# A two-layer gated cross-attention kernel: the passage between the layers and the end as single lists of calls, new orders on four engines, eleven copies moved to ScalarE

**Profiler page.** One profiled execution on the slowest core, in us unless ns is written; L12 is line 12 of the kernel. 1 busy time (PEld: TensorE's weight loads), 2 busy tenths in 40 slices (PEclk: granted clock), 3 DMA queues, 4 the chain that ended last, 5 costly groups with the idle time before them and its releaser, 6 DMA issues.

```text
span 556.1 us, 11903 instructions
## 1 busy us (share of the span) xinstructions
PE 513.3 (92%) x4206; PEld 440.6 (79%) x4206; DVE 465.6 (84%) x988; ACT 291.8 (52%) x558; POOL 171.4 (31%) x304
## 2 busy tenths in 40 slices
PE   3779898999999999999999888898999999999987
PEld 2568787898989989989889676667798888878776
DVE  3799899998888988898899989799889898968454
ACT  4767445355455545554675636662645464544522
POOL 3766633345335343344344112121111112010010
PEclk9799999999999999999999988899999999999999
DMA  8920200000000000000134110000000000000000
GB/s 278 368 82 2 76 1 1 1 2 1 2 0 0 0 0 0 0 0 0 58 87 124 58 48 1 2 2 1 11 11 2 12 1 11 2 11 2 11 11 10
DMA packets 17069, 17.92 MB, mean 32 GB/s; under 512 B 2816, under 2 KB 14208, under 8 KB 17024
## 3 DMA queue, kind: packets, MB, share of 16 engines
q1 hardware_dynamic: 16592, 16.74, 9.6%
q10 hardware_dynamic: 432, 0.59, 0.3%
HBM read 16.27 MB, written 1.05 MB: 31 GB/s over the span
## 4 chain that ended last, share of the span: by engine, by line
PE 70%; DVE 16%; issue 6%; POOL 3%; ACT 2%; DMA 1%; SPq 0%; DVEq 0%; POOLq 0%; ACTq 0%
PE bank L1914 13%; PE bank L1920 12%; PE bank L1915 11%; PE bank L1916 11%; PE bank L2017 5%; PE bank L1995 4%; PE bank L1984 4%; PE bank L2204 3%; PE bank L2187 2%; PE bank L2052 2%; PE bank L2174 2%; DMA W1raw<-in_Wv 1%; POOL rs L468 1%; DVE Mx L1402 1%; DVE ss L1224 1%
## 5 line engine op out<-in xcount | busy, mean ns | idle before, releaser
L468 POOL TENSOR_TENSOR rs<-rs,neg_half 128x4 f32<-128x4 f32 x64 | 66.1, 1033 | 5.0
L797 ACT ACTIVATE V<-bank 128x512 f32<-128x512 f32 x64 | 38.5, 602 | 33.1 <-PE bank L2187 33.1
L435 POOL TENSOR_TENSOR var<-mv,eps 128x1 f32<-128x1 f32 x32 | 6.7, 209 | 156.5 <-DVE mv L1456 101.5
L1402 DVE TENSOR_REDUCE Mx<-bank 128x4 f32<-128x512 f32 x64 | 43.8, 688 | 9.5 <-PE bank L2174 9.4
L1914 PE MATMUL bank<-W1h,xfT 128*128 128x352 f32 (+1 forms) x128 | 47.1, 368 | 3.6 <-issue 1.2
L478 POOL TENSOR_TENSOR Pr<-Pr,rinv 128x512 f32<-128x512 f32 x32 | 34.1, 1067 | 52.1 <-DVE rinv L1271 52.0
L1914 PE MATMUL bank<-W1h,xaT 128*128 128x512 f32 (+1 forms) x80 | 33.8, 422 | 9.6 <-DVE Qs L1251 5.3
L1916 PE MATMUL bank<-W1h,xfT 128*128 128x352 f32 (+1 forms) x128 | 41.4, 323 | 0.0
L1915 PE MATMUL bank<-W1l,xfT 128*128 128x352 f32 (+1 forms) x128 | 41.4, 323 | 0.0
L466 POOL TENSOR_TENSOR rs<-ss,p_eps 128x4 f32<-128x4 f32 x64 | 15.0, 235 | 78.3 <-DVE ss L1224 66.1
L1914 PE MATMUL bank<-Woh,OTh 128*128 128x256 f32 x128 | 37.3, 291 | 0.0
(11 more groups left out here) (216 smaller groups left out, 1652.2 us busy)
## 6 DMA issues: line engine op xcount, KB each, us to landing
W1raw<-in_Wq SPq DMA_DIRECT2D x9, 256.0 KB, 5.3
Woraw<-in_Wo SPq DMA_DIRECT2D x4, 512.0 KB
W1raw<-in_e_gate SPq DMA_DIRECT2D x8, 176.0 KB, 2.7
W1raw<-in_e_up SPq DMA_DIRECT2D x8, 176.0 KB, 3.0
stage<-in_WuT SPq DMA_DIRECT2D x1, 1024.0 KB
stage<-in_WgT SPq DMA_DIRECT2D x1, 1024.0 KB
stage<-in_WdT SPq DMA_DIRECT2D x1, 1024.0 KB
out_x<-X SPq DMA_DIRECT2D x8, 128.0 KB, 1.7
```

The lines of the kernel that those rows point to most:

```text
L468: e.tensor_tensor(rs[:, cols], rs[:, cols], neg_half[:, cols], ALU.pow).then_inc(rs_done, 1)
L797: e.activation(E2[:, j % 4, :], sa_bank[:, :], ACT.Exp, scale=float(D1) ** -0.5)\
L1402: e.tensor_reduce(Mx[:, a:a + HG * (HG - 1) + 1:HG], scored[:, :] .rearrange("p (h k) -> p h k", h=HG), AX.X, ALU.max).then_inc(smax_done, 1)
```

**Starting point.**

- time, median of 3 runs: 558.29 us (557.49 to 558.79)
- profiled execution: time, span: 558.15 us, 556.1 us
- TensorE matmul (PE) busy: 513.3 us, 92%
- VectorE (DVE) busy: 465.6 us, 84%
- ScalarE (ACT) busy: 291.8 us, 52%
- GpSimd (POOL) busy: 171.4 us, 31%
- chain that ended last, by engine: PE 70%, DVE 16%, issue 6%, POOL 3%, ACT 2%, DMA 1%

**Reference program.**

```python
x = x + tanh(g_xattn[0]) * L0_xattn(layernorm(x), ctx)   # 16 heads of 128, rms-normed q and k, softmax, Wo
x = x + tanh(g_ffn[0])   * L0_ffn(layernorm(x))          # ternary weights: silu(up) * gate, down
x = x + tanh(g_xattn[1]) * L1_xattn(layernorm(x), ctx)   # 32 heads of 8, rotary positions, softmax, Wout + bias
x = x + tanh(g_ffn[1])   * L1_ffn(layernorm(x))          # 8 experts of 176, softmax gate, top 2
```

**Modification.**

- `last_batch` and `between_layers` (and step 1 of layer 1) become one list, `crossing`, on each engine, and steps 7 and 8 of layer 1 become `closing`. Calls that belonged to the two functions are interleaved in new orders.
- The orders in `opening`, `layer0_step` and `layer1_step` are changed too, on all four engines.
- Eleven copies out of PSUM go from VectorE to ScalarE: `save_pt` of batches 0 and 1 (eight), `t1q_save` of batches 0 and 1, `t2_save` of batch 0.
- `c_save` gets a wait, since `move_v` now comes later, and `move_v(0)` two.

The core of the diff (the lists of calls are far longer):

```diff
@@ ScalarE
+            def t1q_save(b):
+                e.wait_ge(t1_done, b + 1)
+                wait_ge(e, sc_done, SG * b)
+                e.activation(QT1.rearrange("p t q -> p (t q)"), m1[:, :].bitcast(F16), ACT.Copy).then_inc(t1q_saved, 1)
+            def t2_save(b):
+                e.wait_ge(t2_done, b + 1)
+                wait_ge(e, st_done, SG * b)
+                e.activation(QT2.rearrange("p t q -> p (t q)"), m2[:, :].bitcast(F16), ACT.Copy).then_inc(t2_saved, 1)
+            def save_pt(b, g):
+                e.wait_ge(pt_done, GROUPS * b + g + 1)
+                wait_ge(e, o_done, GROUPS * b + g)
+                e.activation(PT[:, :], tq_bank[:, :], ACT.Copy).then_inc(pt_saved, 1)
...
             def c_save(b):
                 e.wait_ge(qkv_done, b + 1)
+                wait_ge(e, va_done, 2 * (b - 1))
...
             def move_v(b):
                 e.wait_ge(vn_saved, b + 1)
                 wait_ge(e, av_done, SG * b)
+                if is_step(b, 0):
+                    e.wait_ge(tq_done, SLOTS)
+                    e.wait_ge(tk_done, SLOTS)
...
@@ TensorE, layer0_step (from the scores of group 0)
+                turn_hidden(i - 2, 0)
+                out_project(i - 1, 1)
                 scores(i, 0)
-                project_v(i, 2)
-                out_project(i - 1, 1)
                 values(i - 1, 3)
-                turn_hidden(i - 2, 0)
                 turn_q(i, 1)
+                turn_k(i, 1)
                 project_q(i, 2)
                 project_k(i, 2)
+                out_project(i - 1, 2)
+                project_v(i, 2)
                 turn_p(i, 0)
-                turn_k(i, 1)
-                out_project(i - 1, 2)
+                turn_hidden(i - 2, 1)
+                scores(i, 1)
                 values(i, 0)
-                scores(i, 1)
-                out_project(i - 1, 3)
-                turn_hidden(i - 2, 1)
...
@@ TensorE, the crossing (a part)
+            def crossing():
...
+                c_turn(0)
+                project_v(7, 3)
+                gate(6, 0)
+                up(6, 0)
                 c_project(0)
-                scores(i - 1, 3)
-                turn_hidden(i - 2, 0)
-                values(i - 1, 2)
-                up(i - 2, 1)
-                out_project(i - 1, 1)
+                turn_q(7, 3)
+                turn_k(7, 3)
+                values(7, 1)
+                up(6, 1)
+                out_project(7, 0)
+                scores(7, 3)
+                turn_p(7, 2)
                 t1(0)
-                turn_p(i - 1, 3)
+                out_project(7, 1)
                 c_turn(1)
...
+            batches(e, opening, layer0_step)
+            crossing()
+            steps(layer1_step)
+            closing()
```

More of the change, by code:

```diff
@@ L309, in last, with batches @@
             return min(t, SLOTS - 1) if isinstance(t, int) else t
-        def batches(e, opening, step, last_batch):
+        def batches(e, opening, step):
             opening()
@@ L315, in batches, with steps @@
                 step(i)
[L316 to L322, removed]
+        def steps(step):
+            for i in range(2, B - 1):
+                step(i, i + 2 < B, i + 3 < B)
         def load_kv(e, c):
@@ L409, in _ @@
                 load1(n)
[L411 to L415, removed]
+            for b in range(B):
+                e.wait_ge(dres_done, b + 1)
+                e.dma_start(io["out"][b], X[:, b, :]).then_inc(out_done, 16)
             e.wait_ge(out_done, 16 * B)
@@ L578, in layer0_step @@
                 rms_k(i, 2)
-                ln_f(i - 1)
                 normalise(i, 1)
                 rms_q(i, 3)
+                ln_f(i - 1)
                 rms_k(i, 3)
                 normalise(i, 2)
-            def last_batch(i):
-                rms_q(i, 0)
-                rms_k(i, 0)
+            def crossing():
+                rms_q(7, 0)
                 ln_c(0)
[L589 to L603, removed]
+                rms_k(7, 0)
+                normalise(6, 3)
+                rms_q(7, 1)
+                rms_k(7, 1)
+                normalise(7, 0)
+                rms_q(7, 2)
+                rms_k(7, 2)
+                ln_f(6)
+                ln_c(1)
+                normalise(7, 1)
+                rms_q(7, 3)
+                rms_k(7, 3)
                 ready_layer1()
-                ln_c(1)
-                normalise(i - 1, 3)
-                ln_f(i - 1)
+                normalise(7, 2)
+                normalise(7, 3)
+                ln_f(7)
                 ln_c(2)
@@ L925, in opening @@
[L925 to L932, removed]
+                save_pt(1, 3)
+                out_hi(1, 3)
+                square_q(2, 2)
+                exponentials(2, 0)
+                square_k(2, 2)
+                save_kt(2, 1)
+                save_qt(2, 1)
+                hidden_hi(0, 1)
@@ L1017, in _, with crossing @@
-            batches(e, opening, layer0_step, last_batch)
-            def between_layers(i):
-                c_save(0)
-                hidden_hi(i - 2, 0)
-                move_v(0)
-                c_stack(0)
-                exponentials(i - 1, 3)
-                out_hi(i - 1, 2)
-                t1k_save(0)
-                tanh_up(i - 2, 1)
-                c_inputs(1)
-                c_ctx(1)
-                out_hi(i - 1, 3)
-                hidden_hi(i - 2, 1)
-                split_hi(i, B, 2)
-                c_save(1)
-                c_stack(1)
-                ffn_in_hi(i - 1)
-                t1k_save(1)
-                c_ctx(2)
-                tanh_up(i - 1, 0)
+            def crossing():
+                save_v(7, 0)
+                square_q(7, 0)
+                square_k(7, 0)
+                sines(7)
+                tanh_up(5, 1)
+                exponentials(6, 3)
+                square_q(7, 1)
+                out_hi(6, 2)
+                square_k(7, 1)
+                save_qt(7, 0)
+                save_kt(7, 0)
+                hidden_hi(5, 0)
+                split_hi(7, 7, 0)
+                exponentials(7, 0)
+                save_kt(7, 1)
+                save_v(7, 1)
+                square_q(7, 2)
+                save_qt(7, 1)
+                square_k(7, 2)
+                out_hi(6, 3)
+                save_v(7, 2)
+                hidden_hi(5, 1)
+                split_hi(7, 7, 1)
+                save_kt(7, 2)
+                exponentials(7, 1)
+                save_qt(7, 2)
+                square_q(7, 3)
+                square_k(7, 3)
+                ffn_in_hi(6)
+                split_hi(8, 8, 2)
+                c_inputs(0)
+                save_v(7, 3)
+                c_ctx(0)
+                out_hi(7, 0)
+                tanh_up(6, 0)
+                exponentials(7, 2)
+                c_save(0)
+                c_ctx(1)
+                out_hi(7, 1)
+                save_kt(7, 3)
+                save_qt(7, 3)
+                c_stack(0)
+                t1q_save(0)
+                exponentials(7, 3)
+                tanh_up(6, 1)
+                c_inputs(1)
+                t1k_save(0)
+                out_hi(7, 2)
+                split_hi(8, 8, 3)
+                hidden_hi(6, 0)
+                c_save(1)
+                out_hi(7, 3)
+                hidden_hi(6, 1)
+                c_stack(1)
+                split_hi(8, 8, 4)
+                ffn_in_hi(7)
+                c_ctx(2)
+                t1k_save(1)
+                t1q_save(1)
+                tanh_up(7, 0)
+                t2_save(0)
+                exp_group(0, 0)
+                move_v(0)
@@ L1062, in between_layers @@
+                exp_group(1, 1)
                 d_inputs(0)
[L1063 to L1068 removed]
+                exp_group(1, 2)
+                c_inputs(3)
+                tanh_chunk(0, 0)
+                exp_group(1, 3)
+                exp_group(1, 4)
+                route(0)
+                c_save(3)
+                ov_save(1, 0)
+                exp_group(1, 5)
+                exp_group(1, 6)
@@ L1069, in layer1_step @@
+                tanh_chunk(0, 1)
+                exp_group(1, 7)
+                c_stack(3)
+                tanh_chunk(0, 2)
+                ht_hi2(0, 0)
+                ov_save(1, 1)
+                t1k_save(3)
+                ht_hi2(0, 1)
+                tanh_chunk(0, 3)
+                ot2_save(1)
+                ht_hi2(0, 2)
+                ht_hi2(0, 3)
+                c_ctx(4)
+                d_inputs(1)
+                move_v(2)
+            def layer1_step(i, frt, far):
                 if frt:
@@ L1092, in layer1_step, with closing @@
                 tanh_chunk(i - 1, 3)
+                if frt:
+                    t1k_save(i + 2)
                 ot2_save(i)
                 ht_hi2(i - 1, 2)
-                if frt:
-                    t1k_save(i + 2)
                 ht_hi2(i - 1, 3)
                 d_inputs(i)
-                if nxt:
-                    move_v(i + 1)
-            def last_step(i):
-                tanh_chunk(i - 1, 0)
```

(375 more changed lines are left out.)

858 lines of the change are left out of this document (346 added, 512 removed).

**After the run.** The kernel now needs 0.74% less time.

| | before | after |
|---|---|---|
| time, median of 20 executions | 558.22 us (556.81 to 559.29) | 553.96 us (549.87 to 557.42) |
| ratio | | 0.9926, 95% interval 0.9908 to 0.9944 |
| profiled execution: time, span | 558.15 us, 556.1 us | 554.65 us, 552.2 us |

A forecast was written before the change was run, and what follows sets the result against it. TensorE was taken to bound the two loops, leaving gains only in opening, crossing and end: 558.3 + 1 - 3 - 6.5 - 0.5 = 549.3 us. Expected 549 us, 8 times in 10 between 540 and 558.

The forecast's parts named there:

- Opening: 40 to 110 us: eight PT copies moved from VectorE to ScalarE win about half of TensorE's 5.9 us idle, -3 us.
- Loop of layer 0 and steps of layer 1: The two loops: TensorE leaves nothing to win, a badly placed wait is paid in every pass, +1 us.
- Crossing: 268 to 400 us: three copies less on VectorE and interleaved batches win 5 us idle and 1.5 us clock, -6.5 us.
- End: 490 to 556 us: idles 7.8 us, mostly in the last batch's serial tail, whose work stays, -0.5 us.
- VectorE's work kept apart from GpSimd's: No place in the kernel given: no row with a price for it, so nothing was counted.

**Why the prediction came out wrong.**

The main cause of the measured 4.3 us is the opening, which ends 7.2 us sooner in the profiled executions (122.3 to 115.1 us at the first projection of the hardware loop); steps of layer 1 that are 0.7 us longer each take 3.0 us of that away, and the crossing, which was to bring most, brings nothing. The forecast of 549 us had the direction right and the stages wrong: against it the crossing is 7.0 us short and the repeated steps 2.3 us, while the opening is 4.2 us ahead.

- **Opening, forecast -3 us, measured -7.2 us.** The forecast held that VectorE, busy 65.9 of 70 us, set the pace, so that taking 5.5 us of copies off it would pay half of TensorE's 5.9 us of idle time. That step failed. With the copies moved alone VectorE was busy 61.3 us, yet the loop began 0.5 us later and the kernel took 559.47 us: in the kernel before, TensorE's matmuls had waited only 0.5 us for these copies from 20 to 122 us. With the new orders but the copies on VectorE the loop began 2.0 us later than before, and TensorE waited 6.4 us for the copies, with VectorE busy 62.1 of 70 us. Only both together win: 4.9 us at the same clock. What bound the opening was which call stood behind which in the engines' lists, not the sum of VectorE's work. The forecast's number nearly holds for the stretch it looked at: from 40 to 110 us TensorE's idle time fell by 2.65 us, and the rest was won outside it. Of the 2.3 us beyond the 4.9, the clock explains about half: from 16 to 23 us the execution before ran at the lower level and the one after did not. Three other kernels with the same new opening began their loop at 117.4, 116.6 and 116.3 us, with 6.8, 3.4 and 0 us at the lower level; the remaining 1.2 us is a difference between executions at the same clock, and luck for the ledger.
- **Loop of layer 0 and steps of layer 1, forecast +1 us together, measured +0.3 and +3.0 us.** The mechanism was named, a wait paid in every pass, but its size was off: 3.3 us in place of 1. The looped batches went from 36.4 to 36.5 us, the steps of layer 1 from 25.2 to 25.9 us. With the old step put back alone the kernel took 549.39 us and the step 25.16 us: it is the step's own order. TensorE idles 0.54 us in the new step and 0.10 us in the old one. That VectorE does an expert's activation ahead of the low part of the output projection's operand fits, but this swap wasn't tried alone.
- **Crossing, forecast -6.5 us, measured +0.5 us.** Of this, 5 us were to come from idle time that interleaving fills, and 1.5 us from a better clock. The clock is the step that failed: it got worse. The lower clock covered 10.2 us of the old crossing and 23.9 us of the new one. The new crossing took 117.3, 114.9, 112.8 and 112.1 us in profiled executions that spent 23.9, 17.1, 10.2 and 10.2 us of it at the lower clock (the third with 32 idle matmuls put in); the old one took 116.8 us at 10.2 us. At the same clock the new order is thus worth 4.0 to 4.7 us, near the 5 us that had been counted, and the clock takes it back. With the old crossing put back the kernel took 553.08 us, as fast as with the new one, and spent 6.6 to 11.0 us at the lower clock in all, where the changed kernel spent 13.1 to 34.4 us. Why the clock falls more in the new order stays open. That idle gaps make it fall fits one trace (TensorE waits 1.52 us right before the first fall); but in another kernel with the same crossing the same wait, 1.54 us, brought no fall, and 32 idle matmuls put into the gaps left 10.2 us at the lower clock, which the unfilled crossing also had in one execution.
- **End, forecast -0.5 us, measured -0.5 us.** The number was met, with 3.4 us at the lower clock there; no run isolates the end, so this may be luck.
- **VectorE's work kept apart from GpSimd's, counted as nothing.** GpSimd's two costly groups stayed as they were (1033 and 1014 ns for the power, 1067 and 1086 ns for the normalisation). It wasn't tried alone. The Trainium skill, "SBUF — State Buffer", section "Who interferes with whom", describes an exclusive lock on a port pair that the two engines share; no run here isolates it.

The range, 540 to 558 us, held the median. With the old step put back the kernel meets the forecast's number, 549.39 us, but by luck: the opening wins more than was counted, and those four executions were also less at the lower clock than the changed kernel's (17.5 against 24.3 us in the middle one).

**What to carry to other kernels.**

A busy share near one does not make an engine the limit when every engine works through a fixed list: moving 5.5 us of copies off an engine busy 94% of a stretch won nothing here until the lists were reordered with it, and the reordering of that stretch won nothing without the move. What the other engines wait for tells more: before the change TensorE waited 0.5 us for those copies. Put a new order of a repeated step to its own test, since 0.7 us in it is paid on every pass and can hide under a gain elsewhere. Before crediting a stretch with the time it saves, compare its granted clock in several executions, and take marks from the engine that bounds it, not from one whose calls the change moves about.

**What the runs showed of the hardware.**

The same kernel, executed 20 times, took 549.87 to 557.42 us, and 88% of that variance (correlation 0.94, squared) goes with the time TensorE spent at its lower clock, 13.1 to 34.4 us; before the change the times were within 2.5 us. One us at the lower clock went with 0.32 us of time over those executions. The clock fell at 316 us and at 350 us of the profiled execution, after stretches in which TensorE waited 1.52 and 1.75 us for VectorE. The Trainium skill, "TensorE: Matmul & The Clock Gate", section "What's actually happening", says that the gate follows how busy TensorE has been; the changed kernel's trace agrees in that 1.52 us of idle stand right before the first fall, but with the eight copies back on VectorE the same kernel had a wait of 1.54 us at the same place and the clock stayed up, so that such a wait alone does not tell whether it falls.
